# Probabilities of two pairs turned by VectorE and exchanged through DRAM, first weights in column parts, new order

**Trace summary.** The page is one execution under the profiler, slowest core; times in us unless marked ns, Lnnn a source line. Parts: engine busy times, 40 slices in busy tenths (PEclk is TensorE's granted clock), DMA queues, the critical chain, the costliest instruction groups (busy, mean ns, idle before and its releaser), DMA issues. The chain is left out here.

```text
span 402.9 us, 9421 instructions; the slowest of 8 cores (401.6 to 402.9 us)
## 1 busy us (share of the span) xinstructions
PE 386.7 (96%) x3207; PEld 357.7 (89%) x3207; DVE 290.8 (72%) x1070; ACT 232.2 (58%) x721; POOL 199.2 (49%) x303
## 2 busy tenths in 40 slices
PE   8999999999999999999999999999999999999980
PEld 8889999898989898999988899988999999999860
DVE  2474868569678778887898979968664656467686
ACT  3388986776525534143557898667863363454452
POOL 2203231633256664745468671452862553575785
PEclk9999999999999999999999999999999999999995
DMA  7995053003300001202008104022000000000012
GB/s 196 218 159 150 2 158 86 2 1 86 94 2 2 2 0 39 80 2 60 1 2 114 48 18 108 14 61 59 2 2 2 13 2 0 15 2 20 2 59 80
DMA packets 14805, 19.74 MB, mean 49 GB/s; under 512 B 932, under 2 KB 14758, under 8 KB 14758
## 3 DMA queue, kind: packets, MB, share of 16 engines
q1 hardware_dynamic: 14752, 19.14, 19.3%
q10 hardware_dynamic: 6, 0.00, 0.0%
HBM read 17.57 MB, written 1.57 MB: 48 GB/s over the span
## 5 line engine op out<-in xcount | busy, mean ns | idle before, releaser
L1231 ACT ACTIVATE probs<-scores,neg_max 128x128 f32<-128x128 f32 x192 | 74.4, 393 | 11.5 <-DVE neg_max L1770 11.1
L103 PE MATMUL psum<-high,hT_low 128*128 128x384 f32 x192 | 69.6, 362 | 0.0
L104 PE MATMUL psum<-low,hT_high 128*128 128x384 f32 x192 | 64.6, 337 | 0.0
L105 PE MATMUL psum<-high,hT_high 128*128 128x384 f32 x192 | 64.6, 336 | 0.0
L1770 DVE CUSTOM_DVE_ANT_0 scores<-psum,edge_bias 128x128 f32<-128x128 f32 x192 | 43.0, 285 | 7.2 <-issue 4.4
L103 PE MATMUL psum<-xT_high,low 128*128 128x256 f32 x144 | 42.1, 293 | 0.4 <-DVE xT_low L1734 0.4
L103 PE MATMUL psum<-hT_high,low 128*128 128x256 f32 x144 | 41.8, 290 | 0.6 <-DVE hT_low L1944 0.6
L2779 POOL TENSOR_TENSOR z<-z,gain 128x384 f32<-128x384 f32 x28 | 28.6, 1023 | 26.4 <-DVE z L1938 17.0
L1262 ACT ACTIVATE x<-y,y_shift,y_rstd 128x384 f32<-128x384 f32 x30 | 21.0, 704 | 34.7 <-POOL y_shift L2752 34.4
L104 PE MATMUL psum<-hT_low,high 128*128 128x256 f32 x144 | 40.6, 282 | 0.0
L105 PE MATMUL psum<-hT_high,high 128*128 128x256 f32 x144 | 40.6, 282 | 0.0
(11 more groups left out here) (156 smaller groups left out, 1115.8 us busy)
## 6 DMA issues: line engine op xcount, KB each, us to landing
out_dram<-x SPq DMA_DIRECT2D x8, 192.0 KB, 2.0
raw<-in_L_gnn_WlT_dram SPq DMA_DIRECT2D x2, 576.0 KB, 9.1
raw<-in_L_gnn_WsT_dram SPq DMA_DIRECT2D x2, 576.0 KB, 7.4
raw<-in_L_gnn_WrT_dram SPq DMA_DIRECT2D x2, 576.0 KB, 4.8
raw<-in_L_gnn_W_leftT_dram SPq DMA_DIRECT2D x2, 576.0 KB, 5.5
raw<-in_L_gnn_W_rightT_dram SPq DMA_DIRECT2D x2, 576.0 KB, 4.8
raw<-in_L_gnn_W_linT_dram SPq DMA_DIRECT2D x2, 576.0 KB, 5.0
x<-in_x_dram SPq DMA_DIRECT2D x1, 768.0 KB, 14.4
```

Source lines behind the costliest of these rows:

```text
L103: pe.matmul(out, sl, mh, start=(i == 0), stop=False)
L104: pe.matmul(out, sh, ml, start=False, stop=False)
L105: last = pe.matmul(out, sh, mh, start=False, stop=(i == n - 1))
L1231: ins = act.activation(core.probs[:, g, pos, :], core.scores[:, g, pos, :], ACT.Exp, scale=-1.0, bias=core.neg_max[:, g, pos:pos + 1], acc ...
```

**Timings so far.**

- median of 3 runs: 404.77 us (404.61 to 405.41)
- the profiled execution: 404.67 us
- its span, slowest core: 402.9 us (cores 401.6 to 402.9)
- granted TensorE clock of the cores: 0.989 to 0.992
- busy: TensorE, VectorE, ScalarE, GpSimd: 386.7, 290.8, 232.2, 199.2 us
- moved by DMA: 19.74 MB, mean 49 GB/s

**Task.**

```python
x = _layernorm(x + L0(x, adj))   # attention
x = _layernorm(x + L1(x, adj))   # two layers: softmax similarity, three linears, context, norm, relu
x = _layernorm(x + L2(x, adj))   # attention
x = _layernorm(x + L3(x, adj))   # two layers: left/right scores, linear, context, norm, relu
# L0, the block that the change touches (b graphs, h heads):
q, k, v = heads(x @ Wq + bq), heads(x @ Wk + bk), heads(x @ Wv + bv)
scores = einsum('bhqd,bhkd->bhqk', q, k) / sqrt(32)
scores = scores + beta * adj
scores = where(adj > 0, scores, -9e15)
probs = softmax(scores, axis=-1)
out = einsum('bhqk,bhkd->bhqd', probs, v)
```

**Patch.**

1. In block L0, for pairs 3 and 4 (`EXCHANGED`, both graphs), `transpose_probs` and `probs_out` are gone. VectorE transposes all the 128x1536 probabilities of a graph in blocks of 32x32 into `scores` (`turn_probs`), one DMA writes that to a tensor in DRAM, and four DMAs read it back, each to 32 partitions, in runs of 1536 bytes, into `probs`, where the blocks then stand transposed. Scores and probabilities of these graphs are laid out by blocks of 32 columns with the heads inside, so ScalarE, VectorE and TensorE read and write them with strides.
2. The first two matrices (Wq and Wk of L0) are loaded and split in three column parts each, instead of three row parts of Wq and the whole of Wk.
3. Warm-ups: 5, 0, 4 instead of 12, 2, 10.
4. The order of the steps is new on every engine and in the queue of loads, over the whole program.

```diff
+EXCHANGED = [(2, 0), (2, 1), (3, 0), (3, 1)]
+def exchanges(k, g):
+    return sum(1 for n in EXCHANGED if n[1] == g and n[0] <= k)
+def blocks(tile, g):
+    return tile[:, g, :, :].rearrange("p h t -> p (h t)").rearrange("p (b h r) -> p b h r", b=HC, h=H)
+def head_of(tile, k, g, pos):
+    return blocks(tile, g)[:, :, pos, :] if (k, g) in EXCHANGED else tile[:, g, pos, :]
...
-    def load_first(c):
-        sp.dma_start(core.raw[:, 0, c, :], mats[0][c * P:(c + 1) * P, :]).then_inc(core.first_loaded[c], 16)
+    def load_first(n):
+        cols = mats[n // CH].rearrange("(c p) n -> p c n", p=P)[:, :, (n % CH) * P:(n % CH + 1) * P]
+        sp.dma_start(first_columns(core.raw, n), cols).then_inc(core.first_loaded[n], 16)
...
+    def part_probs(k, g):
+        sp.wait_ge(core.probs_turned[g], exchanges(k, g))
+        sp.dma_start(spare[g, :, :], core.scores[:, g, :, :].rearrange("p h t -> p (h t)")).then_inc(
+            core.probs_parted[g], 16)
+    def join_probs(k, g):
+        sp.wait_ge(core.probs_parted[g], 16 * exchanges(k, g))
+        parts = spare[g, :, :].rearrange("(a i) (b n) -> b i a n", a=HC, b=HC)
+        for b in range(HC):
+            sp.dma_start(blocks(core.probs, g)[b * HD:(b + 1) * HD, :, :, :].rearrange("p a h r -> p a (h r)"),
+                         parts[b, :, :, :]).then_inc(core.probs_joined[g], 16)
...
     load_first(2)
-    load_matrix(1)
-    load_adj(0, 0, 2)
+    load_first(3)
+    load_first(5)
+    load_first(4)
     load_matrix(2)
...
     load_matrix(5)
+    load_matrix(7)
+    load_matrix(6)
     load_v_bias(1)
+    part_probs(2, 0)
+    load_adjT(1)
+    join_probs(2, 0)
     load_o_bias()
-    load_adjT(0)
-    load_adjT(1)
-    load_matrix(6)
-    load_matrix(7)
+    part_probs(2, 1)
     load_matrix(8)
+    join_probs(2, 1)
+    part_probs(3, 0)
+    join_probs(3, 0)
+    part_probs(3, 1)
+    join_probs(3, 1)
...
-WARM_UPS = 12, 2, 10
+WARM_UPS = 5, 0, 4
...
     def project(k, m, matrix, bank, done, ready):
-        if matrix > 0:
+        if matrix > 1:
             weights.need(matrix)
+        else:
+            pe.wait_ge(core.first_low_split, CH * matrix + m + 1)
...
     def heads_product(k, g):
-        pe.wait_ge(core.pT_ready, 6 * k + 3 * g + 3)
+        if (k, g) in EXCHANGED:
+            pe.wait_ge(core.probs_joined[g], 16 * HC * exchanges(k, g))
+        else:
+            pe.wait_ge(core.pT_ready, turns(k, g, 2))
...
     def score_max(k, g, i):
+            if exchanges(k - 1, g) > 0:
+                dve.wait_ge(core.probs_parted[g], 16 * exchanges(k - 1, g))
...
+    def turn_probs(k, g):
+        if k < PAIRS:
+            dve.wait_ge(core.probs_ready, 6 * k + 3 * g + 3)
...
+        flat = "p h t -> p (h t)"
+        dve.transpose(core.scores[:, g, :, :].rearrange(flat), core.probs[:, g, :, :].rearrange(flat)).then_inc(
+            core.probs_turned[g], 1)
```

The new order of TensorE around the first exchanged products (steps between are whole projections, linears and transposes):

```diff
     project_q(3, 1)
     transpose_probs(1, 1, 2)
-    transpose_probs(2, 0, 0)
-    transpose_probs(2, 0, 1)
+    project_k(3, 2)
     heads_product(1, 1)
...
-    heads_product(2, 0)
     transpose_h(1, 0, 1)
     linear(0, 0, 1, 2)
-    transpose_probs(2, 1, 0)
     similarity(1, 0, 0)
-    transpose_probs(2, 1, 1)
+    heads_product(2, 0)
     project_q(3, 2)
```

More of the change, by code:

```diff
@@ L248, in __init__ @@
         self.pT_ready = sem("pT_ready")
+        self.probs_turned = both("probs_turned")
+        self.probs_parted = both("probs_parted")
+        self.probs_joined = both("probs_joined")
         self.pv_done = sem("pv_done")
@@ L407, in y_place, with load_and_store @@
     return (core.heads_out if j >= 8 * PAIRS - 2 else core.y)[:, j % 2, :]
-def load_and_store(sp, core, a, out):
+def load_and_store(sp, core, a, out, spare):
     x_in = a["x"].rearrange("g p d -> p g d")
@@ L557, in project @@
         at = (m % 2) * 2 * P
-        first = matrix == 0 and m == 0
         mm = split_matmul(pe, ps[:, bank, at:at + 2 * P], [
-            (wh[:, c, cols], wl[:, c, cols], core.xT_high[:, c, :], core.xT_low[:, c, :]) for c in range(CH)],
-            (lambda c: pe.wait_ge(core.first_low_split, c + 1)) if first else None)
+            (wh[:, c, cols], wl[:, c, cols], core.xT_high[:, c, :], core.xT_low[:, c, :]) for c in range(CH)])
         if m != 0:
@@ L903, in tensor_program @@
     turn_heads(3, 0)
-    linear(2, 0, 0, 2)
-    context(0, 1, 0)
     linear(0, 1, 1, 0)
     linear(0, 1, 1, 1)
+    transpose_h(2, 0, 1)
+    context(0, 1, 0)
+    linear(2, 0, 0, 2)
+    transpose_h(3, 0, 0)
     similarity(2, 0, 1)
-    transpose_h(3, 0, 0)
+    context(2, 0, 0)
     head_scores(3, 1)
-    context(2, 0, 0)
     transpose_h(1, 1, 0)
     linear(2, 0, 1, 0)
+    similarity(3, 0, 0)
+    transpose_delta(0, 1, 1)
     linear(0, 1, 1, 2)
-    transpose_probs(3, 1, 0)
-    transpose_delta(0, 1, 1)
-    similarity(3, 0, 0)
+    linear(1, 1, 0, 0)
+    context(0, 1, 1)
+    transpose_delta(2, 0, 1)
+    similarity(1, 1, 0)
     linear(2, 0, 1, 1)
-    context(0, 1, 1)
-    transpose_probs(3, 1, 1)
-    transpose_probs(3, 1, 2)
     linear(2, 0, 1, 2)
[L923 to L926, removed]
+    linear(1, 1, 0, 1)
+    linear(1, 1, 0, 2)
+    transpose_h(1, 1, 1)
+    context(2, 0, 1)
+    similarity(1, 1, 1)
     transpose_delta(3, 0, 0)
[L928 to L931, removed]
     linear(3, 0, 0, 0)
     linear(3, 0, 0, 1)
+    heads_product(3, 1)
+    linear(3, 0, 0, 2)
+    turn_heads(3, 1)
+    linear(1, 1, 1, 0)
+    linear(1, 1, 1, 1)
+    transpose_delta(1, 1, 0)
+    transpose_h(2, 1, 0)
+    context(3, 0, 0)
     transpose_h(3, 0, 1)
-    linear(1, 1, 0, 2)
+    context(1, 1, 0)
     similarity(3, 0, 1)
     transpose_x(4, 0)
[L938 to L949, removed]
     linear(1, 1, 1, 2)
     transpose_delta(1, 1, 1)
+    linear(3, 0, 1, 0)
+    linear(3, 0, 1, 1)
+    linear(3, 0, 1, 2)
+    transpose_delta(3, 0, 1)
     transpose_x(4, 1)
@@ L1368, in scalar_program @@
     exponentials(0, 1, 0)
+    exponentials(0, 1, 1)
     probs_out(0, 0, 0)
@@ L1371, in scalar_program @@
     probs_out(0, 0, 2)
+    exponentials(0, 1, 2)
     q_out(1, 0)
     q_out(1, 1)
-    exponentials(0, 1, 1)
+    q_out(1, 2)
     heads_copy(0, 0)
-    exponentials(0, 1, 2)
-    q_out(1, 2)
     probs_out(0, 1, 0)
@@ L1410, in scalar_program @@
     exponentials(2, 0, 1)
+    exponentials(2, 0, 2)
+    probs_out(1, 1, 2)
+    normalise(2)
     q_out(3, 0)
-    probs_out(1, 1, 2)
-    probs_out(2, 0, 0)
+    heads_copy(1, 1)
     q_out(3, 1)
-    heads_copy(1, 1)
-    exponentials(2, 0, 2)
+    exponential(0, 0, 1)
+    normalise(3)
+    h_out(1, 0, 0)
     exponentials(2, 1, 0)
-    exponential(0, 0, 1)
-    normalise(2)
-    probs_out(2, 0, 1)
-    h_out(1, 0, 0)
-    probs_out(2, 0, 2)
-    normalise(3)
     exponentials(2, 1, 1)
@@ L1484, in scalar_program @@
     relu(2, 1)
+    split_high(9)
+    split_high(10)
+    relu(3, 0)
+    h_out(2, 1, 1)
+    h_out(3, 1, 0)
     exponential(2, 1, 0)
-    h_out(2, 1, 1)
-    relu(3, 0)
+    split_high(11)
     q_out(4, 0)
     q_out(4, 1)
-    h_out(3, 1, 0)
-    split_high(11)
+    relu(3, 1)
+    q_out(4, 2)
     exponential(2, 1, 1)
-    q_out(4, 2)
     exponential(3, 1, 0)
+    h_out(3, 1, 1)
     normalise(10)
-    relu(3, 1)
+    normalise(11)
     exponentials(4, 0, 0)
@@ L1515, in scalar_program @@
     probs_out(4, 0, 2)
+    q_out(5, 2)
     out_high(4, 0)
     split_high(13)
+    split_high(14)
     normalise(13)
     normalise(14)
-    exponentials(5, 0, 0)
     probs_out(4, 1, 0)
@@ L1525, in scalar_program @@
     x_high(6, 1)
+    exponentials(5, 0, 0)
+    out_high(4, 1)
     exponentials(5, 0, 1)
-    out_high(4, 1)
     exponentials(5, 0, 2)
@@ L1548, in scalar_program @@
     exponentials(6, 0, 0)
+    out_high(5, 1)
     x_high(7, 0)
     x_high(7, 1)
-    out_high(5, 1)
     exponentials(6, 0, 1)
+    exponentials(6, 0, 2)
     m_high(4, 0, 0)
-    exponentials(6, 0, 2)
     exponentials(6, 1, 0)
@@ L1569, in scalar_program @@
     probs_out(6, 0, 2)
-    split_high(16)
     exponential3(4, 0, 0)
+    linear_copy3(4, 0, 0)
     linear_copy3(4, 0, 1)
     exponential3(4, 0, 1)
+    out_high(6, 0)
     delta_out(4, 0, 0)
-    out_high(6, 0)
     h_high3(5, 0, 0)
+    h_high3(5, 0, 1)
     probs_out(6, 1, 0)
-    h_high3(5, 0, 1)
     probs_out(6, 1, 1)
     probs_out(6, 1, 2)
+    delta_out(4, 0, 1)
     exponentials(7, 0, 0)
-    delta_out(4, 0, 1)
     exponentials(7, 0, 1)
     exponentials(7, 0, 2)
+    m_high(5, 0, 0)
     probs_out(7, 0, 0)
     exponentials(7, 1, 0)
+    exponentials(7, 1, 1)
     normalise3(4, 0, 0)
-    m_high(5, 0, 0)
+    normalise3(4, 0, 1)
+    out_high(6, 1)
     m_high(5, 0, 1)
-    normalise3(4, 0, 1)
+    m_high(5, 0, 2)
+    exponentials(7, 1, 2)
     split_high(17)
-    m_high(5, 0, 2)
-    relu(4, 0)
     linear_copy3(5, 0, 0)
-    exponentials(7, 1, 1)
-    out_high(6, 1)
-    exponentials(7, 1, 2)
+    linear_copy3(5, 0, 1)
     probs_out(7, 0, 1)
     probs_out(7, 0, 2)
+    relu(4, 0)
     relu(4, 1)
+    out_high(7, 0)
```

(251 more changed lines are left out.)

863 lines of the change are left out of this document (416 added, 447 removed).

**Predicted.** The prediction took TensorE to bound the kernel, busy for 386.7 of 402.9 us. From 404.77 us it took 6.8 for transposes and 1.3 for the start, added 0.8 for waits: 397.5 us, between 394.6 and 401.5.

**Outcome.** Change in run time: -0.38%.

| | before | after |
|---|---|---|
| median, 20 runs each | 404.99 us | 403.62 us (402.11 to 405.66) |
| ratio | | 0.9962, interval 0.9949 to 0.9976: faster by 0.4% |
| the profiled execution and its span | 404.67, 402.9 us | 404.32, 402.6 us |
| spans of the eight cores in it | 401.6 to 402.9 us | 399.8 to 402.6 us |
| TensorE busy, slowest core | 386.7 us | 382.0 us |

Faster, but by 1.4 us where 7.3 had been forecast, and outside the forecast range.

What follows compares the result with a forecast made beforehand.

Steps and rivals of the forecast that it cites:

- straight off the end: TensorE over the whole kernel: matrix work taken from the middle shortens the time in full, unless a wait replaces it.
- 48 transposes, 0.142 us each, 6.8 us: TensorE in pairs 3 and 4: removing the 48 transposes of probabilities, 0.142 us each, saves 6.8 us.
- 0.8 us for new short waits: TensorE, no place given: new short waits add 0.8 us to the time.
- Busy 96%: TensorE over the whole kernel: it bounds the kernel, being busy for 386.7 of 402.9 us.
- About 1.3 us earlier at the start: Start: column parts let the first projection begin sooner and fewer warm-ups delay transposes of x less, about 1.3 us earlier.
- An estimate of about 2.2 us: VectorE in pairs 3 and 4: four added transposes of 128x1536 take about 2.2 us each, 9 us in all.
- 12 to 15 us per trip: Exchange in pairs 3 and 4: four round trips through DRAM, 768 KB each way, take 12 to 15 us each.
- The covering of the trip: Between exponentials and head products: the new order puts other matrix work there, so the DRAM trip is mostly covered.
- The sum: Whole kernel: 404.77 - 6.8 - 1.3 + 0.8 = 397.5 us.
- The strongest way to a slower end: Exchange: crowded trips last 29 us, 2.5 us uncovered in each of four, 10 us back, 406.7 us; slower had chance 0.10.

**Why the prediction was wrong.**

The direction was right, and so was the idea that a trip through DRAM can be hidden. The size was wrong, 7.3 us forecast against 1.4, and with it the step that carried it: that matrix work taken from the middle comes "straight off the end". It didn't. The main cause is that TensorE, with less to do, waited for other engines, and more so in the new order of steps: 2.5 us more between 24 and 385 us on a core at full clock. Wider spacing of its instructions took about 1.9 us more, for a reason that stays open. Of the 6.8 us forecast for the 48 transposes the median core of eight kept about 1.0: 1.5 were never there, 2.4 were lost even when the transposes were struck from the old kernel with nothing in their place, some 1.6 went with the new order and 0.3 with the exchange (the last two are differences between runs, not runs of their own). Point by point:

**"48 transposes, 0.142 us each, 6.8 us."** Mis-sized. The 0.142 us was the busy time of one line divided by its count, and the last matmul of each group of four is counted there with its whole 0.27 us, though the next instruction starts under it. So it isn't true in general that busy time over count is what one instruction adds; for short groups it is too much. Twelve in a row in the trace before show the true step:

```profile
67.02 1.47 PE L604 MATMUL psum<-ident,probs 128*128 128x128 f32 x12
```

(1.47 - 0.27) / 11 is 0.109 us. Added up from each start to the next, all transposes of probabilities took 20.8 us of TensorE before and 15.4 after on core 6: 5.3 us for the 48, not 6.8. The Trainium skill, TensorE: Matmul & The Clock Gate, Part 2: What happens when you issue a matmul, has the drain of a matmul overlap the fill of the next one; the row agrees.

**"0.8 us for new short waits."** This is the step that failed most. On a core at full clock TensorE's idle time grew by 4.2 us, from 15.9 to 20.1. About 1.5 us of it is at the start, and 2.5 us between 24 and 385 us, in waits for VectorE and ScalarE. The only waits that the prediction named were at the exchange; of those there was one, of 0.3 to 0.6 us on three of eight cores, in place of one that the others had right behind it. With the exchange taken out of the new kernel and the rest kept, the gaps after 24 us were the same within 0.11 us in each window. And with the 48 transposes merely struck from the old kernel only 2.9 of some 5 us reached the median core; 1.7 went into new waits, for instance 0.8 us for VectorE and 0.7 us for ScalarE. "Busy 96%" had been read as "TensorE alone bounds the kernel". In truth others were close behind. That it was VectorE above all is likely and not shown. Two windows of VectorE in the trace before (core 6):

```profile
200.00:220.00 20.00, 17.93 (x72) 1.00 0.40 58
240.00:260.00 20.00, 18.68 (x72) 1.00 0.21 61
```

It was busy for 16.5 to 17.9 of each 20 us from 160 to 240 us, and in that stretch the largest wait grew from 0.4 to 1.1 us (at 201 us after), for VectorE. But at 240 to 260 us it was busier still and TensorE had no gap, so what counts is whether a result is ready when its turn comes, not the share of busy time.

**"About 1.3 us earlier at the start."** Right for a typical core, of hardly any use for the time. The first projection began 1.1 us earlier on core 6 (8.82 to 7.71 us) and the second head product, at 35 us, 1.5 us earlier. But the warm-ups had hidden how unevenly the loads come, and kept the clock up, a risk for which the prediction had no term. Before, the second head product began at 35.3 to 36.4 us on the eight cores; after, at 34.3 to 37.3, as TensorE waits for data on some cores, and on two of them (cores 2 and 5) then fell to 0.57 and 0.63 of the clock over 4 us. The slowest core counts. With only the old numbers of warm-ups put back, the median core got 1.3 us slower, the second head product began at 35.7 to 36.6 us, no core of 72 had a mean clock of 0.987 or less, against 19 of 160, and the time was 403.96 us, 0.3 more than with the change, within the noise.

**"An estimate of about 2.2 us" for a VectorE transpose and "12 to 15 us per trip".** Near: 1.75 us each, 7 in all, and 11.5 to 13.8 us from the start of a transpose to the product where the product waited for it. The trip brings the turned 32x32 blocks to their partitions. The Trainium skill, VectorE: DVE Perf Modes, The three transpose paths, says that VectorE turns 32x32 blocks only; all its transposes in these runs are of such blocks, so no run tests that. The covering of the trip was forecast rightly, but it is no gift: with half of the exchange put into the old order, the kernel took 408.86 us (ratio 1.007), as TensorE stood still for 1.5 to 3.8 us before one product and five of eight cores lost their clock there.

**The sum.** The median core of eight went from 402.5 to 400.2 us: 1.3 for the early start and 1.0 for all the rest, as the run with the old warm-ups shows (401.5). On core 6, where it is 2.5 us, TensorE's books read: 5.3 for the transposes and 3.3 for the warm-ups gone, 4.2 of idle time back, and about 1.9 us more in the spacing of other instructions. The last is the remainder of the sum and wasn't tested; the end of a matmul, which is hidden under the next one but not before a wait, is my reading of it. From the median core to the slowest another 0.7 us went: the slowest fell by 1.6 us only (403.5 to 401.9). Clocks lost at the start are what the traces show for it.

The strongest way to a slower end, trips of 29 us with 2.5 us uncovered each, didn't happen: at the median a write took 3.3 us and a read 4.3, not 14.4.

**What to carry to other kernels.**

When the engine that is 96% busy gives up work, ask, stretch by stretch, whether the others will have its inputs ready sooner: leaving the work out altogether, with nothing in its place, is a cheap run that gives the ceiling, in that order of steps, before the replacement is built. Price an instruction by the distance between starts in a long row of them, not by busy time over count. Warm-ups that look like waste can buy evenness among cores, and it is the slowest of eight that counts. An exchange through DRAM is hidden from the moment at which its first step really runs, not from the one at which its data is ready.

**What the runs showed of the hardware.**

- A 768 KB write to DRAM, in rows of 6 KB, landed in 3.3 us at the median, and reads of 192 KB each, four issued one behind the other, in runs of 1536 bytes, in 4.3 us; with them the DMA share between 60 and 140 us was 0.37 instead of 0.13, and matmuls weren't slowed: 384 columns took 337 ns in both traces.
- VectorE turned 128x1536 float32 in 1.75 us, in 32x32 blocks, with strides on neither side. TensorE read probabilities laid out with strides at no cost: 384 matmuls of head products took 12.75 us before and 12.76 after.
- Float32 transposes of 128x128 followed one another every 0.109 us on TensorE at full clock, with 0.27 us from start to end of one.
- TensorE busy for 2.10 of 4 us was followed by a clock of 0.57 over the next 4 us on one core. In another kernel a core was busy for 2.32 of 4 us, with a wait of 1.87 us before the first projection, and then ran at 0.65 and 0.50 over the next two stretches of 4 us. The three cores with such a drop at the start (cores 2 and 5 after the change, one core of that other kernel) ended 1.1 to 2.4 us behind the median core of their execution, the waits themselves included.
